# Two Strassen-like products accumulated in place in PSUM, block sums off GpSimd, weight offset moved

### Which function is being tuned?

```python
xn = _layernorm(x)                                   # x: (8, 2048, 2048)
# attention branch, on a second layernorm of xn
Xn = _layernorm(xn, gamma, beta)
Q, K, V = split(Xn @ W_in + b_in, 3)
K, V = _rotary(K, 1024), _rotary(V, 1024)
A = 0.5 * sum(_cos_sim(K) * _cos_sim(V), axis=-2) + 0.5
s = (A[:, None, :] * Q) @ W_out + b_out + Xn_in      # Xn_in = xn
# feed-forward branch, weights are integers 0..255
W = (wq - 128) * scale[:, None]
g = _silu(down(_silu(gate(xn)) * up(xn)))            # hidden width 5632
out = x + s * g
```

### Which lines change?

Two seven-product results are now kept in the bank and the next product is added on top by TensorE: product 3 (for c21) goes onto product 0 in bank i%2, product 4 (for c12) onto product 1 in bank 2+i%2. Before that, ScalarE copies product 0 out (m4s) and VectorE forms m45 = m4s minus product 1. GpSimd's three block operations of a unit are gone; VectorE has two more operations for c22 (part22) and m45 instead. Blocks c21 and c12 are read out of PSUM by whoever needs them. For the rotated K/V units ScalarE keeps copies e21 and e12. The order of the products changes, the wait for weights is split in two (sums, then differences ahead of product 5), the offset of gate/up weights moves from two units ahead to directly ahead of the sums, and the differences move to the end of the unit before. The buffers for squares are four in place of two.

```diff
@@ TensorE, a unit
-            e.wait_ge(v_wf, summed(i))
+            b_21, b_12 = i % 2, 2 + i % 2
+            e.wait_ge(v_ws, summed(i))
...
-            e.wait_ge(*((a_m4, i) if i >= 1 else (a_pl, 2 * NPL - 2)))
-            product(i, 0, b[:, 8:16], x_21m11)
+            if i >= 2:
+                wait_bank_free(e, 0, i - 2)
...
+            product(i, 0, b_21, b[:, 8:16], x_21m11, last=False)
+            if i >= 2:
+                wait_bank_free(e, 1, i - 2)
+            product(i, 1, b_12, w[:, 1], x_22, last=False)
             if i >= 1:
-                e.wait_ge(a_m5, i)
-            product(i, 1, w[:, 1], x_22)
-            e.wait_ge(*((v_c21, i) if i >= 1 else (a_pl, 2 * NPL)))
-            product(i, 2, w[:, 0], x_11)
+                e.wait_ge(v_m145, i)
+            product(i, 2, 4, w[:, 2], x_11p22)
+            e.wait_ge(a_m4, i + 1)
+            product(i, 3, b_21, w[:, 0], x_11, first=False)
...
-            product(i, 3, a[:, 0:8], x_12m22)
-            if i >= 1:
-                e.wait_ge(v_m145, i)
-            product(i, 4, w[:, 2], x_11p22)
+            e.wait_ge(v_m45, i + 1)
+            product(i, 4, b_12, a[:, 0:8], x_12m22, first=False)
+            e.wait_ge(v_wr, summed(i))
             if i >= 1:
                 e.wait_ge(v_c11, i)
-            product(i, 5, a[:, 8:16], x_21p22)
+            product(i, 5, 5, a[:, 8:16], x_21p22)
@@ GpSimd, a unit
-            e.tensor_tensor(m45, m4s, m5s, ALU.subtract).then_inc(g_m45, 1)
...
-            e.tensor_tensor(c22[s], c12[s], c21[s], ALU.subtract).then_inc(g_dif, 1)
...
-            e.tensor_tensor(c22[s], c22[s], m145, ALU.add).then_inc(g_c22, 1)
@@ VectorE, a unit
+            e.wait_ge(t_m, 7 * i + 2)
...
+            e.tensor_tensor(m45, m4s, ps[2 + i % 2], ALU.subtract).then_inc(v_m45, 1)
...
-            e.tensor_tensor(c21[s], m4s, ps[2], ALU.add).then_inc(v_c21, 1)
...
-            e.tensor_tensor(c12[s], m5s, ps[3], ALU.add).then_inc(v_c12, 1)
...
             e.tensor_tensor(m145, m45, ps[4], ALU.add).then_inc(v_m145, 1)
...
+                e.tensor_tensor(part22, m145, ps[2 + i % 2], ALU.add).then_inc(v_22, 1)
+            e.wait_ge(v_22, 2 * i + 1)
+            e.tensor_tensor(part22, part22, ps[i % 2], ALU.subtract).then_inc(v_22, 1)
             extra(i, 4)
...
             e.tensor_tensor(c11[s], m145, ps[5], ALU.add).then_inc(v_c11, 1)
             extra(i, 5)
+            e.wait_ge(v_22, 2 * i + 2)
+            e.wait_ge(t_m, 7 * i + 7)
+            wait_block_free(e, 1, i)
+            e.tensor_tensor(c22[s], part22, ps[6], ALU.add).then_inc(v_c22, 1)
             if stage == "kv":
+                q = PST_AT[i]
                 e.wait_ge(v_c11, i + 1)
-                product_a(PST_AT[i], m, s)
...
+                product_a(q, i)
+                if rot_odd(i):
+                    e.wait_ge(a_e, copies_to(i) - 1)
+                    cross(q + 1, ps[i % 2], bvP[:, m:m + 1], c11[0], c11[1], e21)
+                e.wait_ge(v_c22, i + 1)
+                product_b(q + (2 if rot_odd(i) else 1), i)
+                if rot_odd(i):
+                    e.wait_ge(a_e, copies_to(i))
+                    cross(q + 3, ps[2 + i % 2], bkP[:, m:m + 1], c22[0], c22[1], e12)
             extra(i, 6)
@@ VectorE, extra(i, j)
             if j == 2:
                 weights_sums(i + 1)
-            if j == 3:
-                weights_differences(i + 1)
...
             if j == 6:
-                weights_offset(i + 2)
+                weights_differences(i + 1)
@@ VectorE, weights_sums
+            if UNITS[i][0] == "gu":
+                for buf in (a, b):
+                    flat = buf.rearrange("p k c -> p (k c)")
+                    e.tensor_scalar(flat, flat, -128.0, None, ALU.add).then_inc(v_wo8, 1)
+                e.wait_ge(v_wo8, 2 * gu_loads_to(k))
@@ ScalarE, a K/V unit
-                e.activation(m5s, ps[1], AF.Identity, bias=bkP[:, m:m + 1]).then_inc(a_m5, 1)
...
+                e.wait_ge(t_m, 7 * i + 4)
+                square(k, ps[i % 2], bvP[:, m:m + 1])
+                if kept:
...
+                    e.activation(e21, ps[i % 2], AF.Identity, bias=bvP[:, m:m + 1]).then_inc(a_e, 1)
```

More of the change, by code:

```diff
@@ L118 @@
     for _u in range(6):
-        for _j in ((1, 3, 5) if _u < 4 else (1, 4)):
+        for _j in ((1, 3, 5) if _u < 5 else (1,)):
             XN_SLOTS[(_first + _u, _j)] = _s
@@ L125 @@
 for _n, _i in ((2, QB + 13), (3, GB + GU_FIRST - 3)):
-    for _w, (_d, _j) in enumerate(((0, 6), (1, 2), (1, 4), (1, 6), (2, 2))):
+    for _w, (_d, _j) in enumerate(((0, 4), (0, 6), (1, 4), (1, 6), (2, 2))):
         SUMS_AT[(_i + _d, _j)] = (_n, _w)
@@ L147, with gu_loads_to, opens @@
 XH_LOADS = xh_loads()
+O_BANKS = (7, 4, 5, 6, 0, 1, 2, 3)
+def gu_loads_to(k):
+    return sum(ld[0][0] == "gu" for ld in LOADS[:k + 1])
+def opens(i):
+    if i < NU and FIRST_UNIT[USE_LOAD[NPL + i]] == i:
+        return USE_LOAD[NPL + i]
+    return None
 def build_program():
@@ L199, in build_program @@
     eps1, eps2 = lnS[:, 4:5], lnS[:, 5:6]
-    fK = G.al("fK", [128, NKT], F32)
+    dVK = G.al("dVK", [128, NKT], F32)
+    a_T = G.al("a_T", [128, NKT], F32)
     early = G.ptr
@@ L234, in build_program @@
     m4s = RT.al("m4s", [128, 512], F32)
-    m5s = RT.al("m5s", [128, 512], F32)
     m45 = RT.al("m45", [128, 512], F32)
     m145 = RT.al("m145", [128, 512], F32)
-    c21, c12, c22, c11 = ([RT.al(f"{n}0", [128, 512], F32)] for n in ("c21", "c12", "c22", "c11"))
+    part22 = RT.al("part22", [128, 512], F32)
+    c11, c22 = [RT.al("c110", [128, 512], F32)], [RT.al("c220", [128, 512], F32)]
     RA = at(88, 24)
@@ L244, in build_program @@
     pst = [at(186 + i, 1).al(f"pst{i}", [128, 512], BF16) for i in range(4)]
-    sqb = [at(190 + 2 * i, 2).al(f"sqb{i}", [128, 512], F32) for i in range(2)]
+    sqb = [at((190, 192, 166, 168)[i], 2).al(f"sqb{i}", [128, 512], F32) for i in range(4)]
     xn2b = [at(194 + 4 * i, 4).al(f"xn2b{i}", [128, D], BF16) for i in range(2)]
     RC = at(194, 12)
-    for name, blocks in (("c21", c21), ("c12", c12), ("c22", c22), ("c11", c11)):
-        blocks.append(RC.al(f"{name}1", [128, 512], F32))
+    c11.append(RC.al("c111", [128, 512], F32))
+    c22.append(RC.al("c221", [128, 512], F32))
+    e21 = RC.al("e21", [128, 512], F32)
+    e12 = RC.al("e12", [128, 512], F32)
     crA = RC.al("crA", [128, 512], F32)
@@ L345, in cross_at, with wait_block_free @@
         return 2 * sum(rot_odd(k) for k in range(o))
-    def wait_block_free(e, name, i):
+    def wait_block_free(e, half, i):
         k = before_in_set(i)
-        half = 1 if name in ("c21", "c11") else 2
         if k is None:
@@ L356, in wait_block_free, with wait_bank_free, copies_to @@
                 e.wait_ge(t_tp, 32)
[L357 to L363, removed]
-            if rot(k):
[L365 to L368, removed]
+        elif UNITS[k][0] == "kv":
+            e.wait_ge(v_p, NPL + 2 * k + half + 1)
+            e.wait_ge(a_sq, sq_at(k) + half + 3)
+            if rot(k):
+                e.wait_ge(v_x, cross_at(k) + half + 1)
+        elif UNITS[k][0] == "q":
+            e.wait_ge(a_q, 4 * (k - QB) + half + 3)
+        else:
+            e.wait_ge(v_h, 2 * (k - GB) + half + 1)
+    def wait_bank_free(e, half, k):
+        e.wait_ge(v_22, 2 * k + 2 - half)
+        if UNITS[k][0] == "kv":
+            e.wait_ge(v_p, NPL + 2 * k + half + 1)
+            e.wait_ge(a_sq, sq_at(k) + half + 1)
+            if rot_odd(k):
+                e.wait_ge(v_x, cross_at(k) + half + 1)
+            elif rot(k):
+                e.wait_ge(a_e, copies_to(k) + half + 1)
+        elif UNITS[k][0] == "q":
+            e.wait_ge(a_q, 4 * (k - QB) + half + 1)
+        elif half == 0:
+            e.wait_ge(v_h, 2 * (k - GB) + 1)
+        else:
             e.wait_ge(a_s2, k - GB + 1)
-        else:
-            e.wait_ge(v_h, 2 * (k - GB) + half)
+    def copies_to(i):
+        return 2 * sum(rot(k) and not rot_odd(k) for k in range(i))
     def summed(i):
@@ L812, in wait_pst, with product_a, product_b, cross @@
                 e.wait_ge(d_pst[q % 4], 16 * (q // 4))
-        def product_a(q, m, s):
+        def product_a(q, i):
+            _, m, _ = UNITS[i]
             wait_pst(q)
-            e.scalar_tensor_tensor(pst[q % 4], c11[s], fK[:, m:m + 1], c21[s],
+            e.scalar_tensor_tensor(pst[q % 4], ps[i % 2], bvP[:, m:m + 1], c11[cset(i)],
                                    ALU.add, ALU.mult).then_inc(v_p, 1)
-        def product_b(q, m, s):
+        def product_b(q, i):
+            _, m, _ = UNITS[i]
             wait_pst(q)
-            e.scalar_tensor_tensor(pst[q % 4], c22[s], bvP[:, m:m + 1], c12[s],
+            e.scalar_tensor_tensor(pst[q % 4], ps[2 + i % 2], bkP[:, m:m + 1], c22[cset(i)],
                                    ALU.add, ALU.mult).then_inc(v_p, 1)
         cross_count = list(range(1, 17))
-        def cross(q, x0, f0, y0, x1, f1, y1, spent):
-            own(e.scalar_tensor_tensor(crA, x0, f0, y0, ALU.add, ALU.mult))
```

(120 more changed lines are left out.)

144 lines of the change are left out of this document (57 added, 87 removed).

### What did one profiled run look like?

One profiled execution on the slowest core, in us unless ns is written; L12 is line 12 of the kernel. 1 busy time (PEld: TensorE's weight loads), 2 busy tenths in 40 slices (PEclk: granted clock), 3 DMA queues, 4 the chain that ended last, 5 costly groups with the idle time before them and its releaser, 6 DMA issues.

```text
span 2804.1 us, 38230 instructions; the slowest of 8 cores (2776.1 to 2804.1 us)
## 1 busy us (share of the span) xinstructions
PE 2579.7 (92%) x11940; PEld 1186.1 (42%) x12176; DVE 1678.8 (60%) x2127; ACT 527.8 (19%) x878; POOL 1090.1 (39%) x888
## 2 busy tenths in 40 slices
PE   4888888899887989989889999999989999999999
PEld 3533333334343434434334444444434444444444
DVE  4468887874676588887888777765435223222232
ACT  3432222233221212211111222221000000000000
POOL 4448767745464444465565443333223000000000
PEclk8999999999998999999999999999999999999999
DMA  7714322367867576654654743335998754464432
GB/s 202 162 29 79 78 60 57 72 115 149 179 138 133 86 143 123 132 123 106 146 116 94 140 89 68 67 66 163 254 270 218 232 173 165 135 207 158 154 109 68
DMA packets 238087, 368.59 MB, mean 131 GB/s; under 512 B 139200, under 2 KB 149568, under 8 KB 228672
## 3 DMA queue, kind: packets, MB, share of 16 engines
q0 software_dynamic: 32112, 153.14, 28.4%
q1 hardware_dynamic: 205776, 213.00, 26.8%
HBM read 409.10 MB, written 98.57 MB: 181 GB/s over the span
## 4 chain that ended last, share of the span: by engine, by line
PE 67%; DVE 14%; DMA 8%; issue 7%; POOL 3%; ACT 1%; DVEq 1%; SPq 0%; POOLq 0%; ACTq 0%
PE ps L1410 37%; PE ps L1503 22%; PE ps L1492 6%; DVE wA L898 2%; PE ps L1377 2%; DMA s_scr<-xs 2%; DMA wB<-wu 2%; DVE wS L884 1%; DMA h_scr<-hst 1%; DMA x_h<-x 1%; POOL c L682 1%; DMA x_t<-x 1%; DVE wS L886 1%; DVE wB L897 1%; DVE wS L883 1%
## 5 line engine op out<-in xcount | busy, mean ns | idle before, releaser
L1503 PE MATMUL ps<-wdB,hT 128*128 128x512 bf16 x2760 | 605.0, 379 | 2.9
L1410 PE MATMUL ps<-xT,wS 128*128 128x512 bf16 x2005 | 472.5, 385 | 2.4 <-issue 0.2
L1503 PEld LDWEIGHTS ps<-wdB,hT 128*128 128x128 bf16 x2816 | 275.5, 98 | 332.2
L1410 PE MATMUL ps<-xT,wB 128*128 128x512 bf16 x1004 | 271.9, 416 | 121.1 <-DVE wA L898 120.1
L682 POOL TENSOR_TENSOR c<-c,m 128x512 f32<-128x512 f32 x128 | 193.8, 1514 | 360.5 <-DVE m L990 360.3
L1410 PEld LDWEIGHTS ps<-xT,wS 128*128 128x128 bf16 x2048 | 203.9, 100 | 253.4 <-issue 25.6
L675 POOL TENSOR_TENSOR c<-c,c 128x512 f32<-128x512 f32 x128 | 184.9, 1445 | 311.1 <-DVE c L972 293.1
L1123 DVE TENSOR_TENSOR fst<-ps,sdB 128x512 f32<-128x512 f32 x64 | 44.3, 692 | 369.6 <-PE ps L1503 369.6
L1410 PE MATMUL ps<-sumB,wS 128*128 128x512 bf16 x1001 | 242.4, 382 | 1.2
L1410 PE MATMUL ps<-sumB,wA 128*128 128x512 bf16 x1003 | 241.6, 381 | 1.1
L1410 PE MATMUL ps<-sumB,wB 128*128 128x512 bf16 x1003 | 240.5, 379 | 1.1
(11 more groups left out here) (111 smaller groups left out, 2962.6 us busy)
## 6 DMA issues: line engine op xcount, KB each, us to landing
wdB<-wd_scr POOLq DMA_DIRECT2D x24, 1408.0 KB, 13.0
wA<-wg POOLq DMA_DIRECT2D x49, 512.0 KB, 6.3
wB<-wu POOLq DMA_DIRECT2D x49, 512.0 KB, 8.2
h_scr<-hst SPq DMA_DIRECT2D x176, 128.0 KB, 2.1
wd_scr<-wd POOLq DMA_DIRECT2D x16, 1408.0 KB, 16.7
hT<-h_scr SPq DMA_DIRECT2D x16, 1408.0 KB, 7.7
x_t<-x SPq DMA_DIRECT2D x16, 1024.0 KB, 8.1
x_h<-x SPq DMA_DIRECT2D x32, 512.0 KB, 9.1
```

Of the source, the lines that this page charges most:

```text
L1410: ins = e.matmul(ps[j], a[:, k, :], b[:, k, :], start=(k == 0), stop=(k == 7))
L1503: ins = e.matmul(ps[t % 8], hT[il][:, k, :], wdB[SLOT_OF[n]][:, k, :], start=(k == 0), stop=(k == NHT - 1))
```

### How fast was the old version?

| | before |
|---|---|
| time, median of 3 (lowest to highest) | 2807.98 us (2804.88 to 2816.45) |
| the profiled execution: its time, its span | 2805.94 us, 2804.1 us |
| busy: TensorE, VectorE, ScalarE, GpSimd | 2579.7, 1678.8, 527.8, 1090.1 us |
| TensorE, VectorE, GpSimd busy in 300 to 450 us (K/V units) | 128.0, 123.7, 112.4 of 150 us; granted clock 0.94 |
| the same in 1300 to 1500 us (gate/up units) | 181.1, 163.9, 115.5 of 200 us; granted clock 0.97 |
| the same in 2100 to 2500 us (down projection) | 396.5, 132.7, 33.0 of 400 us; granted clock 1.00 |
| TensorE's wait for the weight differences, in 240 to 600, 600 to 750, 780 to 1740 us | 46.8, 4.1, 56.9 us |
| one seven-product unit without a wait, in the timeline near 1460 to 1483 us | 7 products, 1.72 us apart: about 12.1 us |

### Faster or slower?

New time over old: 0.9841, so faster.

| | before | changed |
|---|---|---|
| time, median (lowest to highest), 4 runs each on one chip | 2812.22 us (2804.88 to 2817.39) | 2766.61 us (2763.27 to 2771.52) |
| ratio to before, 95% interval | | 0.9841 (0.981 to 0.9872) |
| the profiled execution: its time, its span | 2805.94 us, 2804.1 us | 2767.95 us, 2766.2 us |
| busy: VectorE, ScalarE, GpSimd | 1678.8, 527.8, 1090.1 us | 1534.3, 452.9, 523.9 us |

The change makes the kernel 1.6% faster, 45.6 us by the medians; 90 us were forecast, and 2766.6 us lies just above the range.

A forecast was written before the change was run, and what follows sets the result against it. TensorE was taken as the limit in the 128 units, with at most about 150 us to be had; 76 us of waits and 14 us of low clock saved, 2808 minus 90, gave 2718 us, 8 chances in 10 for 2682 to 2765 us.

The forecast's parts named there:

- 44 us come back and 76 us saved: TensorE's 120 us of waits for weight differences: some 34 us return in K/V and 10 us elsewhere, 76 us saved.
- In K/V some 34 us of m45 waits come back: Eight odd rotated K/V units: the loop through m45 is 3 us and 5.4 us too long, about 34 us in all.
- Elsewhere 10 us: Outside K/V 10 us of waits return; in gate/up the m45 loop takes 11 to 12 us, under a unit's 12.1 us.
- The differences come 8.6 us later, so the wait for them vanishes: In the 128 units differences may come five products later, so TensorE's 120.1 us wait at unit starts should nearly vanish.
- SBUF operations shorten from 1.4 to 1.5 us to about 0.75 us, without GpSimd's block sums: VectorE's operations on SBUF alone take 1.4 to 1.5 us beside GpSimd's block sums, about 0.75 us without, and should shorten.
- Half of the 31 us at the low clock come back, 14 us: A unit's first product, after the wait, runs 31 us longer than the last at lower clock; about half saved, 14 us.
- The strongest way to the other side: GpSimd's remaining work keeps SBUF operations slow; m45 exceeds all 128 units by 1.5 us, 192 us; about 2850 us; slower: 0.06.

### Why was the prediction half right?

The direction was right, and so was the mechanism that it named as the price: product 4 (the fifth) of a unit needs m45 (the difference of the unit's first two products), and m45 stands on VectorE behind everything that follows the last product of the unit before. The size was wrong, 90 us forecast and 45.6 us measured. The main cause: this wait for m45, which the change created, cost 95.0 us on the slowest core, and with 17.9 us for m4s and 7.6 us at the first unit it took back the whole 120.1 us that TensorE had waited for weight differences before. The forecast had 44 us come back and 76 us saved; on the slowest core none of the 76 us was saved. What it gained came in part from other waits, which the forecast did not count: all waits of TensorE fell from 205.8 to 185.6 us, 8.7 us of it at the scaled rows of the first stretch and 9.6 us at transpositions that wait for VectorE. The mean granted clock rose from 0.969 to 0.975. So the right direction for the slowest core is partly luck; on the fastest cores, where m45 cost 65 us, about 30 us of the 120 us were saved.

- "In K/V some 34 us of m45 waits come back": the sum is nearly right, 32.5 us, but in part by luck. Behind the eight odd rotated units the waits are 2.3 and 4.2 us in turn (3.4 us in the last), 25.3 us together, where 3 and 5.4 us were forecast. The other 7.2 us fall in four earlier units without rotation, which the forecast did not name. The K/V stretch is 18.2 us shorter.
- "Elsewhere 10 us": the step that failed. In gate/up they are 62.3 us for m45 and 9.7 us for m4s (ScalarE's copy of the first product) on the slowest core. The forecast took a usual unit (two hidden products and the differences, 4 to 5 us behind c22) for all 88. About 30 us of them were hidden products (the gate/up results that are stored for the down projection) standing on VectorE until an earlier store of their buffer had landed, which the forecast did not consider, although it had put m45 behind them. With eight buffers in place of four, these waits vanished and the kernel took 2743 us in place of 2767 us. Another 26 us came from seven units that carried three token sums each, 5.6 us on VectorE, some of them with differences of 5.0 us behind. With one sum a unit the cores with little waiting for stores took 2700 to 2707 us in place of 2726 to 2731 us. With both, the kernel took 2703 to 2708 us on a chip where the kernel before took 2803 us: 3.5% less than before, where the change alone gives 1.6%.
- "The differences come 8.6 us later, so the wait for them vanishes": the wait vanished, but not for that reason. With the differences directly behind the weight sums and TensorE again waiting for both at the start of a unit, only 9.2 us of that wait returned, and the kernel took 2731 us on the same chip with 2803 us before, 2.4% less than before. VectorE is in time for them as its queue now stands; at the end of the unit they delay m45.
- "SBUF operations shorten from 1.4 to 1.5 us to about 0.75 us, without GpSimd's block sums": right in size where an operand now comes from PSUM (0.745 us), half right where both are in SBUF (0.97 us for the second difference). The lowest row that it names with both operands in SBUF has 0.79 us, not 0.75 us. GpSimd's load as such is not the cause: 240 block operations put back on its own scratch, at fixed places, moved that difference only from 0.97 to 1.04 us, and the kernel took 2740 us. The place is what the traces show: before, the difference started 0.3 us behind a GpSimd block sum that the result just ahead of it had released, and took 1.75 us there; moved directly behind the weight sums, it takes 0.685 us.
- "Half of the 31 us at the low clock come back, 14 us": wrong in the seven-product units of the slowest core. The low clock went with the wait: before, the first product took 31 us more than the last one, and now the fifth takes 22.8 us and the sixth 6.8 us more, 29.6 us together.
- Not forecast at all: the plain stage is 14.0 us shorter. TensorE's waits for GpSimd's scaled rows fell there from 34.4 to 25.7 us, and its mean granted clock rose from 0.91 to 0.96. The Q stretch is 13.3 us shorter, where waits of 13.6 us for differences gave way to 7.0 us for m4s.

So the measured gain on the slowest core is 14.0 us in the plain stage, 18.2 in K/V, 13.3 in Q and 2.9 in the output projection, less 10.5 us in gate/up: 37.9 us between the two profiled spans.

The strongest way to the other side, m45 late by 1.5 us in all 128 units, did not come: m45 was waited for 25 times.

What stays open is which part of the change brought the gain in K/V and Q: the shorter operations with a PSUM operand, that VectorE no longer waits for GpSimd's results (22.4 us ahead of the K/V product before), or the new order of the products. Nor is it shown what the new place of the weight offset is worth; on wB it took 1.55 us before and 0.68 us now. None of these was undone alone. Why some cores in each execution wait long for stores and others don't is open, and so is why the kernel with the dummy block operations on GpSimd took 27 us less than the changed one.

### What carries over to other kernels?

When a change makes the matrix engine wait for an operation that used to be off its path, list everything that stands ahead of it in its engine's queue in every kind of unit, with the waits of those operations, and move it to the front or move them behind. A wait for a buffer costs nothing until something urgent queues behind it. And a split of a wait is worth only as much as the time that its second half really comes late: read from the trace when the work would be done at the old place.

### What did the runs show that was not expected?

- An engine freed of work issues its transfers earlier, and that can be worse. GpSimd issued the weight loads 1 us before a unit's end, just ahead of the 128 KB stores of hidden products; the median landing of a store went from 2.2 to 5.8 us, and back to 2.3 us when the loads were issued 4 us later. The median alone doesn't set the loss, though: with dummy operations on GpSimd it was 7.0 to 8.4 us, and products waited for stores 13.2 us at most, where they had waited 36.9 us at 5.8 us.
- Issuing one such store on SyncE's queue took 0.36 us as a rule, but up to 9.7 us in the kernel before and up to 15.6 us in the changed one, and a landing took up to 32.4 and 37.0 us.
- In every execution of the changed kernel the cores fell into two groups, 2725 to 2736 us and 2755 to 2770 us, and not always the same cores; the metric is the slowest core, so the rarer event on one core is paid in full.
